# A sandwich block on eight cores: queries spread by two products per group, bias product taken apart, w3 scaled inside the plan, last norm by halves

### What does this kernel compute?

```python
# x: (1, 2048, 128) float32, 16 heads of 8
def attn(x, Wq, bq, Wk, bk, Wv, bv, Wo, bo):
    q, k, v = x @ Wq.T + bq, x @ Wk.T + bk, x @ Wv.T + bv      # split in 16 heads
    q = q * cos + rotate_half(q) * sin
    k = k * cos + rotate_half(k) * sin
    scores = einsum('bhqd,bhkd->bhqk', q, k) / sqrt(8) + causal
    out = einsum('bhqk,bhkd->bhqd', softmax(scores), v)
    return out @ Wo.T + bo
def ffn(x):
    h = silu((x @ w1_w.T) * w1_s) * ((x @ w2_w.T) * w2_s)      # 128 -> 512
    h = gelu((h @ h1_w.T) * h1_s)                              # 512 -> 512, exact gelu
    h = gelu((h @ h2_w.T) * h2_s)                              # 512 -> 512
    return (h @ w3_w.T) * w3_s                                 # 512 -> 128
x = x + layernorm(attn(layernorm(x)))
x = x + layernorm(ffn(layernorm(x)))
```

### Which lines change?

- `qspread` multiplies Q by four selecting weights per call instead of 16: the product of a group holds the group's 32 features once for each term (16 products over the kernel instead of 64). `qset` makes eight copies of 128x128 per call, one for each head, with a per-partition scale of 0 or 1 (`heads`, four new packed columns) in place of two copies of 128x512. The selecting weights need 3 copies instead of 12, in one task, and a quarter of the zeros.
- `kproj` and `kturn` are split in two tasks (cos and sin half). The low parts of the keys are taken on GpSimd instead of VectorE; one of four normalised tiles instead of two is made on VectorE, the other three on ScalarE. The normalised rows are written over X.
- The order of the units and the numbers of the planner (arrival times, BATCH, urgencies) are changed.
- The product of ones and bo is a task of its own ahead of `proj`, in the same bank; the copy to `yb` for tile 1 is gone.
- w3 is scaled in the plan, behind the splitting of the weights, and not after the last GpSimd task of the plan. hC takes the place of silu.
- The last product goes tile by tile, and the last norm, sum and store are made for each tile in turn, with scale and sum in one operation.

```diff
-for _name, _n in (("ident", P), ("wk", 2 * C), ("bk", 2), ("spare", 1), ("wq", 2 * C), ("wv", C), ("bq", 2),
+for _name, _n in (("ident", P), ("wk", 2 * C), ("bk", 2), ("spare", 1), ("heads", HG), ("wq", 2 * C), ("wv", C), ("bq", 2),
...
-ORDER = [(0, 0), (1, 0), (0, 1), (1, 1), (2, 1), (3, 1), (2, 0), (3, 0)]
+ORDER = [(0, 0), (1, 0), (0, 1), (1, 1), (2, 0), (2, 1), (3, 1), (3, 0)]
...
-VECTOR_TILES = 2
-VECTOR_LOWS = (0, 1, 2, 3)
-BATCH = 7
+VECTOR_TILES = 1
+VECTOR_LOWS = ()
+VECTOR_SUMS = (0, 1, 2, 3)
+BATCH = 6
...
+        for a in range(2):
+            add("pe", 0.88, 0.15, ("kproj", k, a), ("xt", k), banks=1)
+            add("dve", 0.66, 0.09, ("kturn", k, a), ("kproj", k, a), ("tables", k))
+        add(*(("dve", 0.6, 0.09) if k in VECTOR_SUMS else ("pool", 1.2, 0.08)), ("ksum", k), ("kturn", k, 0), ("kturn", k, 1))
...
+    add("pool", 1.25, 0.06, ("wscale", 0), ("w3", 0), ("wlow", 1 + 2 * FT))
...
             sp.wait_ge(k_set, NCH)
+            sp.wait_ge(q_set, 2 * OWN)
             sp.dma_start(w3[:, :, :], w3_in.rearrange("(k p) n -> p k n", p=P)).then_inc(w3_loaded, 16)
-            sp.wait_ge(out_ready, 1)
-            sp.dma_start(out_dram.rearrange("(j p) f -> p j f", p=P), yn[:, :, :]).then_inc(stored, 16)
-            sp.wait_ge(stored, 16)
+            for j in range(OWN):
+                sp.wait_ge(out_ready, j + 1)
+                sp.dma_start(out_dram[j * P:(j + 1) * P, :], yn[:, j, :]).then_inc(stored, 16)
+            sp.wait_ge(stored, OWN * 16)
...
             def qspread(j, n):
-                pe.wait_ge(selects_set, 4)
+                pe.wait_ge(selects_set, nth("selects", 1))
                 pe.wait_ge(q_split, nth("qturn", j))
                 claim("qspread", j, n)
                 for i in range(2):
-                    out = PS[:, bank("qspread", j, n) + i, :].rearrange("p (b h q) -> p h b q", h=HG, q=STEP)
-                    for head in range(HG):
-                        for part, q in enumerate((Qhigh, Qlow)):
-                            last = nc.tensor.matmul(out[:, head, :, :], qsel[:, part, 2 * n + i, head, :],
-                                                    q[:, j * P:(j + 1) * P].rearrange("p (b q) -> p b q", q=STEP),
-                                                    start=(part == 0), stop=(part == 1))
+                    for part, q in enumerate((Qhigh, Qlow)):
+                        last = nc.tensor.matmul(PS[:, bank("qspread", j, n), i * P:(i + 1) * P], qsel[:, part, 2 * n + i, :],
+                                                q[:, j * P:(j + 1) * P], start=(part == 0), stop=(part == 1))
                 last.then_inc(q_spread, 1)
 
             def maxima(u, t, k, keys):
...
-            def proj(j):
-                claim("proj", j)
-                tile = PS[:, bank("proj", j), 0:C]
+            def bias(j):
+                claim("bias", j)
                 pe.wait_ge(tail_loaded, 48)
                 pe.wait_ge(ones_set, 1)
-                nc.tensor.matmul(tile, ones[:, :], bo[:, :], start=True, stop=False)
+                nc.tensor.matmul(PS[:, bank("bias", j), 0:C], ones[:, :], bo[:, :], start=True, stop=False)
+
+            def proj(j):
                 pe.wait_ge(a_biased, nth("abias", j))
-                nc.tensor.matmul(tile, aT[:, j, :], wo[:, :], start=False, stop=True).then_inc(projected_ready, 1)
+                nc.tensor.matmul(PS[:, bank("bias", j), 0:C], aT[:, j, :], wo[:, :], start=False,
+                                 stop=True).then_inc(projected_ready, 1)
...
             pe.wait_ge(w3_scaled, 1)
-            for k in range(FT):
-                pe.wait_ge(g2_done, k + 1)
-                for j in range(OWN):
+            for j in range(OWN):
+                for k in range(FT):
+                    pe.wait_ge(g2_done, k + 1)
                     last = nc.tensor.matmul(PS[:, 4 + j, 0:C], hC[:, k, j * P:(j + 1) * P], w3[:, k, :],
                                             start=(k == 0), stop=(k == FT - 1))
-            last.then_inc(y2_ready, 1)
+                last.then_inc(y2_ready, 1)
...
-                    part, term = ((0, 0), (0, 3), (1, 1))[n - 1]
-                    features = const("ident").rearrange("p (g h d) -> p g h d", g=G, h=HG)
-                    for head in range(HG):
-                        at = TERM * term + D * head
-                        last = nc.scalar.activation(qsel[:, part, :, head, at:at + D], features[:, :, head, :], ACT.Copy)
+                    for part, term in ((0, 0), (0, 3), (1, 1)):
+                        last = nc.scalar.activation(qsel[:, part, :, TERM * term:TERM * (term + 1)],
+                                                    const("ident").rearrange("p (g f) -> p g f", g=G), ACT.Copy)
...
                 act.wait_ge(q_spread, nth("qspread", j, n))
                 mine = slice(BLOCKS * j, BLOCKS * (j + 1))
                 for i in range(2):
-                    last = nc.scalar.activation(QB[:, 2 * n + i, mine, :, :].rearrange("p b h i -> p (b h i)"),
-                                                PS[:, bank("qspread", j, n) + i, :], ACT.Copy)
+                    tile = PS[:, bank("qspread", j, n), i * P:(i + 1) * P].rearrange("p (b q) -> p b q", q=STEP)
+                    for head in range(HG):
+                        last = nc.scalar.activation(QB[:, 2 * n + i, mine, head, :], tile, ACT.Copy,
+                                                    scale=const("heads")[:, head:head + 1])
                 last.then_inc(q_set, 1)
...
-            pool.wait_ge(w3_loaded, 16)
-            pool.wait_ge(tail_loaded, 48)
-            nc.gpsimd.tensor_tensor(w3[:, :, :], w3[:, :, :], s3[:, :].unsqueeze(1).broadcast_to([P, FT, C]),
-                                    ALU.mult).then_inc(w3_scaled, 1)
-            pool.wait_ge(y_var, 2 * OWN + 1)
-            nc.gpsimd.tensor_tensor(rstd2[:, 4:6], var2[:, 4:6], nhalf[:, 0:OWN], ALU.pow).then_inc(y_rstd, 1)
+            for j in range(OWN):
+                pool.wait_ge(y_var, 2 * OWN + 1 + j)
+                nc.gpsimd.tensor_tensor(rstd2[:, 4 + j:5 + j], var2[:, 4 + j:5 + j], nhalf[:, 0:1], ALU.pow).then_inc(y_rstd, 1)
...
             def projected(j):
-                return yb[:, :] if j else PS[:, bank("proj", j), 0:C]
+                return PS[:, bank("bias", j), 0:C]
 
             def ln0(j):
                 dve.wait_ge(projected_ready, nth("proj", j))
-                if j:
-                    nc.vector.tensor_copy(yb[:, :], PS[:, bank("proj", j), 0:C]).then_inc(y_copied, 1)
...
-            dve.wait_ge(y2_ready, 1)
-            y2 = [PS[:, 4 + j, 0:C] for j in range(OWN)]
-            norm_stats(y2, [4, 5], 2 * OWN + 1)
-            normed([yn[:, j, :] for j in range(OWN)], y2, [4, 5], 2 * OWN + 1).then_inc(y_normed, 1)
-            dve.wait_ge(y_normed, 1)
-            dve.wait_ge(x1_ready, OWN)
-            nc.vector.tensor_tensor(yn[:, :, :], x1[:, :, :], yn[:, :, :], ALU.add).then_inc(out_ready, 1)
+            def middle(j):
+                dve.wait_ge(y2_ready, j + 1)
+                norm_stats([PS[:, 4 + j, 0:C]], [4 + j], 2 * OWN + 1 + j)
+                nc.vector.tensor_scalar(yn[:, j, :], PS[:, 4 + j, 0:C], mv2[:, 4 + j, 0:1], None, ALU.subtract).then_inc(y_centred, 1)
+
+            def last_sum(j):
+                dve.wait_ge(y_rstd, 2 * OWN + 1 + j)
+                dve.wait_ge(y_centred, j + 1)
+                dve.wait_ge(x1_ready, OWN)
+                nc.vector.scalar_tensor_tensor(out=yn[:, j, :], in0=yn[:, j, :], scalar=rstd2[:, 4 + j:5 + j], in1=x1[:, j, :],
+                                               op0=ALU.mult, op1=ALU.add).then_inc(out_ready, 1)
+
+            middle(0)
+            last_sum(0)
+            middle(1)
+            last_sum(1)
...
+            "heads": np.where(row[:, None] % TERM // D == np.arange(HG)[None, :], 1.0, 0.0),
```

More of the change, by code:

```diff
@@ L88 @@
 SPREADS = [(1, 0, T // 2), (1, T // 2, T // 2), (2, 0, T), (3, 0, T)]
-VECTOR_TILES = 2
-VECTOR_LOWS = (0, 1, 2, 3)
-BATCH = 7
+VECTOR_TILES = 1
+VECTOR_LOWS = ()
+VECTOR_SUMS = (0, 1, 2, 3)
+BATCH = 6
 HELD = 4
 READER = {"turn": "xt", "kproj": "kturn", "kspread": "kset", "vproj": "vset", "qproj": "qturn", "qspread": "qset",
-          "max": "reduce", "st": "exp", "neg": "negset", "norm": "normal_o", "aturn": "abias", "proj": "ln1",
+          "max": "reduce", "st": "exp", "neg": "negset", "norm": "normal_o", "aturn": "abias", "bias": "ln1",
           "turn2": "xsplit"}
@@ L129, in plan @@
         add("act", 0.5 if k else 0.75, 0.13, ("vset", k), ("vproj", k))
-    for n in range(4):
+    for n in range(2):
         add("act", 0.75, 0.13, ("selects", n), ("keys", 0), ("zero", n > 0))
@@ L135, in plan @@
         for n in range(2):
-            add("pe", 1.8, 0.2, ("qspread", j, n), ("qturn", j), *[("selects", i) for i in (1, 2, 3)], banks=2)
-            add("act", 0.98, 0.13, ("qset", j, n), ("qspread", j, n))
+            add("pe", 0.45, 0.2, ("qspread", j, n), ("qturn", j), ("selects", 1), banks=1)
```

(70 more changed lines are left out.)

33 lines of the change are left out of this document (16 added, 17 removed).

### What did one profiled run look like?

The page is one execution under the profiler, slowest core; times in us unless marked ns, Lnnn a source line. Parts: engine busy times, 40 slices in busy tenths (PEclk is TensorE's granted clock), DMA queues, the critical chain, the costliest instruction groups (busy, mean ns, idle before and its releaser), DMA issues.

```text
span 135.2 us, 3651 instructions; the slowest of 8 cores (131.5 to 135.2 us)
## 1 busy us (share of the span) xinstructions
PE 120.3 (89%) x1318; PEld 88.7 (66%) x1319; DVE 85.8 (63%) x254; ACT 79.0 (58%) x188; POOL 46.6 (34%) x103
## 2 busy tenths in 40 slices
PE   5966999999999998999799999999997697999930
PEld 2424576986886775766476777857775435999930
DVE  5747299979969699988969769501026654805032
ACT  7809267592189736764648767599696101847400
POOL 8703200200002421018996999421475151000020
PEclk9996899999999999999999999999999769999998
DMA  3999940500005799988400000000000000000001
GB/s 93 174 212 311 260 101 0 116 5 0 0 0 119 160 194 238 262 206 249 105 5 2 0 5 0 5 2 5 0 5 5 0 0 0 0 5 0 0 0 39
DMA packets 5314, 9.74 MB, mean 72 GB/s; under 512 B 561, under 2 KB 2098, under 8 KB 5106
## 3 DMA queue, kind: packets, MB, share of 16 engines
q1 hardware_dynamic: 5298, 9.52, 28.9%
HBM read 7.02 MB, written 0.13 MB: 53 GB/s over the span
## 4 chain that ended last, share of the span: by engine, by line
PE 64%; issue 18%; DMA 5%; DVE 5%; POOL 3%; ACT 2%; SPq 1%; POOLq 1%; ACTq 0%
PE PS L623 15%; PE PS L604 14%; PE PS L638 14%; PE PS L542 5%; DMA X<-in_x 5%; PE PS L584 4%; PE PS L561 3%; PE PS L535 2%; PE PS L552 2%; POOL rstd L878 2%; PE PS L572 1%; PE PS L612 1%; POOL w L887 1%; PE PS L660 1%; PE PS L645 1%
## 5 line engine op out<-in xcount | busy, mean ns | idle before, releaser
L786 ACT ACTIVATE PR<-PS 128x512 f32<-128x512 f32 (+3 forms) x96 | 38.3, 501 | 11.6 <-PE PS L623 11.0
L966 DVE TENSOR_REDUCE mpart<-PS 128x1 f32<-128x1024 f32 (+3 forms) x40 | 35.6, 900 | 5.6 <-PE PS L604 5.4
L851 POOL TENSOR_SCALAR_AFFINE_SELECT PR<-PR 128x64 f32<-128x64 f32 x64 | 15.3, 257 | 42.5 <-ACT PR L786 41.6
L623 PE MATMUL PS<-QB,KP 128*128 128x512 f32 (+3 forms) x96 | 25.8, 360 | 0.4 <-ACT PR L786 0.3
L604 PE MATMUL PS<-KP,QB 128*128 128x512 f32 (+1 forms) x80 | 24.9, 399 | 0.3
L638 PE MATMUL PS<-PR,V 128*9 128x128 f32 (+7 forms) x768 | 20.9, 242 | 1.1 <-issue 0.9
L623 PEld LDWEIGHTS PS<-QB,KP 128*128 128x128 f32 x96 | 16.2, 189 | 5.5 <-ACT PR L786 2.8
L638 PEld LDWEIGHTS PS<-PR,V 128*9 128x9 f32 x768 | 15.0, 90 | 7.1 <-issue 5.5
L604 PEld LDWEIGHTS PS<-KP,QB 128*128 128x128 f32 x80 | 13.0, 188 | 4.9 <-issue 3.0
L527 PE MATMUL PS<-warm 128*128 128x512 bf16 x42 | 12.6, 466 | 1.6 <-POOL warm L830 1.4
L973 DVE CUSTOM_DVE_ANT_0 junk<-PS,mask 128x256 bf16<-128x256 f32 x32 | 13.2, 416 | 0.0
(11 more groups left out here) (120 smaller groups left out, 199.1 us busy)
## 6 DMA issues: line engine op xcount, KB each, us to landing
h<-in_h SPq DMA_DIRECT2D x2, 1024.0 KB, 10.5
X<-in_x SPq DMA_DIRECT2D x4, 256.0 KB, 7.4
cos<-in_cos SPq DMA_DIRECT2D x4, 256.0 KB, 8.4
sin<-in_sin SPq DMA_DIRECT2D x4, 256.0 KB, 8.3
KP<-Khigh SPq DMA_DIRECT2D x4, 256.0 KB, 4.4
KP<-Khigh SPq DMA_DIRECT2D x4, 128.0 KB, 2.4
KP<-Klow SPq DMA_DIRECT2D x2, 256.0 KB, 5.2
w<-in_w SPq DMA_DIRECT2D x1, 512.0 KB, 5.8
```

The costliest lines, as they stand in the source:

```text
L623: nc.tensor.matmul(PS[:, bank("st", s), 0:HG * n], KP[:, g, kt * P:(kt + 1) * P], queries, start=True, stop=True).then_inc(st_ready, 1)
L786: nc.scalar.activation(PR[:, s % PRING, :, P - n:P].rearrange("p h (b i) -> p b h i", i=STEP), PS[:, bank("st", s), 0:HG * n].rearrange("p ...
L851: nc.gpsimd.affine_select(tile, tile, [[0, HG], [CORES, STEP]], ALU.is_ge, 0.0, base=CORES - 1, channel_multiplier=-1).then_inc(masked, 1)
L966: last = nc.vector.tensor_reduce(mpart[:, u, at, k // PIECE:k // PIECE + 1], tile[:, 0:plain], AX.X, ALU.max)
```

### How long did it take before?

| | |
|---|---|
| time, median of 3 runs | 137.82 us (137.25 to 146.97) |
| the profiled execution | 136.91 us |
| its span, slowest core | 135.2 us |
| TensorE (PE) busy | 120.3 us, 89% |
| VectorE (DVE) busy | 85.8 us, 63% |
| ScalarE (ACT) busy | 79.0 us, 58% |
| GpSimd (POOL) busy | 46.6 us, 34% |
| chain that ended last | PE 64%, issue 18%, DMA 5%, DVE 5%, POOL 3%, ACT 2% |
| query spreading (`qspread`, L584) | 64 products of 128x128, in four bursts of 16 |
| copies of it (`qset`, L768) | 128x512, 1.1 us for each pair |
| scaling of w3 on GpSimd (L887) | one op of 1.26 us, begun at 110.74 us |
| normalised rows (L1018), tile 1 | 0.35 us at 105.58 us |
| last product of the kernel ends | 129.69 us |
| store issued | 132.74 us |

### Faster or slower?

Slower: a run takes 2.6% more time than it did.

The changed kernel took 141.57 us, median of 4 runs (140.34 to 145.09), and the kernel before 137.53 us beside it. The ratio is 1.026, 95% interval 1.018 to 1.035: slower, where faster was forecast.

A forecast was written before the change was run, and what follows sets the result against it. TensorE was taken to bound the kernel from 20 us to the end of attention, a serial chain behind it. Gains of 2.4 us in the first 100 us and 1.8 us behind attention gave 137.8 - 4.2 = 133.6 us, range 130.8 to 136.9.

The forecast's parts named there:

- ScalarE's extra time: First part: eight query copies for two in each call cost ScalarE an estimated 0.8 us more per call.
- 2.4 us of gain for the first 100 us: Up to the end of attention: the part of 5.3 us less TensorE work that was counted as reaching the end.
- TensorE sets the pace: Between 20 us and the end of attention: TensorE, busy all through both windows of the first part, bounds the time.
- 5.3 us of products: Query spreading: 48 of 64 products taken away, about 0.11 us each, 5.3 us less TensorE work.
- loses some 3 to 4 us there, which helps: First part: VectorE, nearly as full as TensorE, has some 3 to 4 us less work.
- the tail as a sum of pieces: Behind attention: serial chain shortened by bias product 0.4, w3 scaled earlier 0.9, last norm by halves 0.5; 1.8 us.
- The bias product: Behind attention: this product leaves the serial chain, gaining 0.4 us.
- The way to the other side: Joint behind attention loses 2.2 us, ScalarE's copies cancel the early gain, tail gains 1.8: 138.2 us; no separate chance given.

### Why was the prediction wrong?

**The main cause.** ScalarE's eight small copies per call, in place of two wide ones, made the change slower. They took 2.2 us a call instead of 1.1, 8.7 us in all for 32 copies. With two wide copies and everything else of the change left as it is, the kernel took 0.990 of the time before instead of 1.026, attention ended 2.3 us earlier, and the median core was 1.0 us faster than before instead of 2.1 us slower. These wide copies leave out the zeros between the heads, so they are a measure of the cost and not a cure.

**Step that failed: ScalarE's extra time priced, but not put on the chain.** I counted 2.4 us of gain for the first 100 us; measured, from the first statistic to the end of attention, was a loss of 2.6 us. The size of the extra was near: I estimated 0.8 us more a call and it was 1.1. The change's own planner has 1.5 us for a call where 2.2 were measured, so the order of the work was made with too low a price too. I let the extra shrink a gain, since ScalarE was only half busy (2.65 and 2.99 of 5 us). But the four calls stand in front of the turned x, the negated maxima and the first exponents in ScalarE's fixed order. Put alone into the kernel before, the new spreading ended attention 4.5 us later with eight copies than with two, where the copies' own extra is 4 times 1.1 or 4.4 us. TensorE's clock may be part of those 4.5 us, since the cores' mean granted clock from 40 to 45 us was 0.60 with eight copies and 0.97 with two; the runs don't part the two. In the changed kernel the clock was alike with either form of copy (1.00 from 35 to 45 us), and there the copies cost 2.3 us.

The Trainium skill, page "ScalarE: Activation LUTs", section "What ACT_TABLE_LOAD costs", says that an ACTIVATE takes 186 ns and 0.833 ns for each column, and that every operand given as a pointer per partition adds about 93 ns. By it a scaled copy of 128 columns is an estimated 0.39 us and a plain one of 512 columns 0.61 us. The trace agrees: 385 ns and 600 ns.

**Right only in part: "TensorE sets the pace" between 20 us and the end of attention.** I read this from windows in which TensorE was busy for 5.00 of 5 us. With the 48 products gone, the copies wide and the order of the kernel before untouched, attention ended 1.4 us earlier and the kernel took 0.980 of the time before, some 2.8 us less. So of 5.3 us of products between a quarter and a half reached the end (nine early copies of ScalarE went with them), which is near the 2.4 us I had counted, but only while ScalarE's copies stayed as they were. With eight copies a call the same 48 products fewer gave 1.019. A full engine tells that it worked, not that the next link would come sooner by as much as it works less.

**Step that failed: VectorE "loses some 3 to 4 us there, which helps".** The low parts of the keys went to GpSimd, but VectorE then waited for it: a small operation of 0.15 us took 1.22 us, one of 0.29 us took 1.24 us, each while GpSimd ran a low part of 1.3 us. With the GpSimd operations cut to an eighth of their columns, both were short, and attention ended 1.6 us earlier counted from the first statistic, which that run put off by 1.1 us, and 0.2 us earlier counted from the first instruction. The stalls are shown; their share of the loss lies between these two. A like stall stood in the profile before, in the row of the tail that I priced myself (1.27 us beside the scaling of w3); I used it for the gain at the end and didn't ask what new GpSimd work at the start would do. The Trainium skill, page "SBUF — State Buffer", section "Who interferes with whom", says that a VectorE operation with two SBUF inputs contends with a GpSimd one that reads SBUF, and that the later one waits in full; the trace agrees, with 1.22 us of VectorE time beside 1.26 us of GpSimd time. There is a second wait here, seen in the traces only: the planner lets ScalarE normalise once the root is there, while the program waits for the nmr operation of VectorE. In core 1 ScalarE stood idle for 2.42 us before the fourth normalising until that operation was done, though the plan has the normalising start first. No run took it away.

**Step that failed: the tail as a sum of pieces.** The bias product, the scaling of w3 and the last norm were to bring 0.4, 0.9 and 0.5 us. The last norm brought 0.5 (3.0 to 2.5 us). The normalising beside the scaling of w3 fell from 1.27 to 0.35 us, as forecast. But the stretch from the end of attention to the last turn, 8.8 us before, was 10.8 us, and 8.1 us with the 14 warm-up products removed: 0.7 us less than before where 1.3 were forecast. Since only one short unit is left behind tile 1's last one, both tiles' norms come late and together. So VectorE took the last tile's statistics 0.88 us after its product had ended (in that run, core 5), behind the other tile's. And the program runs the warm-up products between the two turns, at a lowered clock, while the second tile's rows are ready. Without these products the kernel took 1.003 of the time before. On the median core the gain was only 0.9 us, since the first feed-forward products then ran at the lower clock and took 1.6 us more. This is the second cause.

**The way to the other side.** It named both causes, the joint behind attention and ScalarE's copies before the first exponents, at 138.2 us, and I gave slower by over 2% a chance of 0.06. The early loss was larger (attention ended 1.6 us later, 2.6 us counted from the first statistic, instead of the 0 us of that case). Behind attention the loss was larger too, 2.0 less 0.5 us where that case has 2.2 less 1.8. And the slowest core lost more than the median one, 5.0 against 2.2 us in the profiled executions. The new order of the units was not shown to be the fault by itself: with the old one the stretch behind attention was 1.7 us shorter and attention 1.7 us longer.

Not settled: the effects weren't shown to add up, and the 1.026 rests on three executions of the changed kernel. In these the slowest core lay 3.3 us behind the median one, in those of the kernel before 2.3 us; whether this extra 1 us belongs to the change or to chance in the arrival of x wasn't tried.

### What carries over to other kernels?

Work taken from a full engine is a gain only as far as no other engine stands in the same chain; before counting it, put the new instructions of the receiving engine in front of what waits behind them in its fixed order, and count them in whole. Splitting one wide operation into several small ones multiplies its fixed part: here two copies of 128x512 took 1.1 us and eight of 128x128 took 2.2 us for an output of the same size. A fixed block of warm-up products is tuned to one schedule: when the chain beside it gets shorter or moves, it becomes the wait, and taking it out gave 1.6 of 2.7 us back here as a slow clock.

### What did the runs show of the hardware that I had not expected?

- Fewer products came with a slower TensorE. In the kernel before with 48 products less and eight copies a call, TensorE of core 5 was busy for 3.00 of 5 us, and the granted clock in the next 5 us was 0.50; with the wide copies it was busy for 3.39 of 5 us, and the clock was 1.00.
- A VectorE operation on 128x4 numbers took 1.22 us beside a GpSimd one of 1.26 us, and 0.27 us beside one of 0.31 us. Those of VectorE that read PSUM were not held in the same way: the maxima over 128x256 took 0.42 us beside a low part on GpSimd and without one.
- TensorE's idle time ahead of the feed-forward part cost 1.6 us in its first group (4.8 instead of 3.1 us) without the warm-up products.
